# Running the experts of a decoder layer in two groups of streams, with PSUM banks as one pool

**Profiler page.** One profiled execution on the slowest core, in us unless ns is written; L12 is line 12 of the kernel. 1 busy time (PEld: TensorE's weight loads), 2 busy tenths in 40 slices (PEclk: granted clock), 3 DMA queues, 4 the chain that ended last, 5 costly groups with the idle time before them and its releaser, 6 DMA issues.

```text
span 141.6 us, 2759 instructions; the slowest of 8 cores (140.0 to 141.6 us)
## 1 busy us (share of the span) xinstructions
PE 130.0 (92%) x917; PEld 96.5 (68%) x917; DVE 92.7 (65%) x303; ACT 87.1 (62%) x194; POOL 73.1 (52%) x124
## 2 busy tenths in 40 slices
PE   6899989999999999899989888879999999999950
PEld 2666746676667888788746454358899889889940
DVE  5067677988989598878999791361765514523782
ACT  2766878768969865975868478667733431322281
POOL 8663889694952927030847337519305347243301
PEclk9999999999999999999999999999999888899998
DMA  3765020297690000000000000000000000000002
GB/s 76 170 135 124 20 64 2 74 292 283 147 312 8 0 5 0 0 0 7 0 0 0 5 0 2 0 0 5 0 0 0 0 5 0 0 0 2 0 0 74
DMA packets 6967, 6.41 MB, mean 45 GB/s; under 512 B 1127, under 2 KB 6698, under 8 KB 6698
## 3 DMA queue, kind: packets, MB, share of 16 engines
q1 hardware_dynamic: 6248, 5.82, 15.3%
q10 hardware_dynamic: 706, 0.43, 1.0%
HBM read 4.93 MB, written 0.26 MB: 37 GB/s over the span
## 4 chain that ended last, share of the span: by engine, by line
PE 71%; DVE 13%; ACT 4%; SPq 3%; issue 3%; DMA 2%; POOL 1%; DVEq 0%
PE bank L752 10%; PE bank L596 6%; DVE negmax L1017 5%; PE bank L642 5%; PE bank L690 5%; PE bank L694 5%; PE bank L620 5%; PE bank L691 5%; PE bank L654 4%; PE bank L595 4%; PE bank L569 3%; PE bank L637 3%; PE bank L605 3%; DMA feat<-feat_cols 2%; PE bank L624 2%
## 5 line engine op out<-in xcount | busy, mean ns | idle before, releaser
L1017 DVE TENSOR_REDUCE negmax<-bank 128x4 f32<-128x512 f32 x48 | 30.8, 682 | 4.1 <-PE bank L596 3.8
L884 ACT ACTIVATE PT<-bank 128x512 f32<-128x512 f32 x48 | 26.0, 596 | 7.2 <-PE bank L620 4.1
L1261 POOL TENSOR_SCALAR_AFFINE_SELECT PT<-PT 128x512 f32<-128x512 f32 x32 | 19.7, 640 | 8.5 <-ACT PT L884 8.5
L1171 DVE TENSOR_TENSOR G<-sg,bank 128x512 f32<-128x512 f32 x14 | 9.6, 687 | 15.6 <-PE bank L694 12.7
L928 ACT ACTIVATE sg<-bank 128x512 f32<-128x512 f32 x14 | 8.3, 596 | 17.4 <-PE bank L694 17.4
L752 PEld LDWEIGHTS bank<-w_f,G 128*128 128x128 f32 x128 | 16.5, 203 | 0.7 <-DVE G L1196 0.2
L752 PE MATMUL bank<-w_f,G 128*128 128x128 f32 x128 | 16.9, 287 | 0.0
L596 PE MATMUL bank<-KD,Qs 128*128 128x512 f32 x32 | 16.9, 582 | 0.0
L777 ACT ACTIVATE Qs<-bank 128x512 fp32r<-128x512 f32 x24 | 14.0, 597 | 4.5 <-PE bank L605 2.6
L1279 POOL TENSOR_TENSOR rs_post<-rs_post,tab 128x2 f32<-128x2 f32 x8 | 5.7, 710 | 19.2 <-DVE rs_post L1088 19.2
L1354 POOL TENSOR_TENSOR acc<-acc,yw 128x512 f32<-128x512 f32 x5 | 6.4, 1272 | 13.0 <-DVE yw L1178 13.0
(11 more groups left out here) (188 smaller groups left out, 294.8 us busy)
## 6 DMA issues: line engine op xcount, KB each, us to landing
w_f<-w_in SPq DMA_DIRECT2D x1, 2048.0 KB, 10.8
KCD<-KC SPq DMA_DIRECT2D x16, 64.0 KB, 2.5
w_f<-w_in SPq DMA_DIRECT2D x1, 1024.0 KB, 7.8
XLT<-xT_in SPq DMA_DIRECT2D x4, 64.0 KB, 3.3
CLT<-cT_in SPq DMA_DIRECT2D x4, 64.0 KB, 3.2
XL<-x SPq DMA_DIRECT2D x4, 64.0 KB, 3.1
Wckv<-w_crosskv ACTq DMA_DIRECT2D x1, 128.0 KB, 3.9
b_rows<-bias_out SPq DMA_DIRECT2D x1, 128.0 KB, 2.6
```

What stands on the lines that cost most here:

```text
L884: nc.scalar.activation(PT[turn(n)][c][:, :], bT[c % 2][:, :], ACT.Exp, scale=SCALE).then_inc(exp_done, 1)
L1017: V.tensor_reduce(negmax[turn(n)][:, c, :], v3(bS[c % 2][:, :], P), AX.X, ALU.max, negate=True).then_inc(s_max, 1)
L1261: G_.affine_select(out=pt, in_=pt, pattern=[[0, 4], [1, P]], compare_op=ALU.is_ge, fill=0.0, base=0, channel_multiplier=-1).then_inc(causa ...
```

**Old kernel.**

| what | value |
|---|---|
| time, median of 3 runs | 141.62 us (141.61 to 141.89) |
| span of the profiled execution (core 3) | 141.6 us |
| spans of the 8 cores | 140.0 to 141.6 us |
| PE busy | 130.0 us (92%), 917 matmuls |
| DVE busy | 92.7 us (65%), 303 instructions |
| ACT busy | 87.1 us (62%), 194 instructions |
| POOL busy | 73.1 us (52%), 124 instructions |
| chain that ended last, by engine | PE 71%, DVE 13%, ACT 4%, issue 3% |
| mean granted TensorE clock of the core | 0.977 |

**Task.**

```python
x = _layernorm(x + self_attn(x))                 # 16 query heads, 4 key heads, head size 8, causal, inner layer norm
x = _layernorm(x + cross_attn(x, ctx_1024))      # 16 heads, no mask
x = _layernorm(x + ffn(x))

def ffn(x):
    # first a causal attention with rotary positions: x = x + attn(rmsnorm(x)) @ wo.T
    h = _rmsnorm(x, ln2_w).reshape(-1, HID)
    logits = jnp.einsum('th,eh->te', h, gate_w)
    topw, topi = jax.lax.top_k(softmax(logits), TOPK)            # TOPK = 2 of E = 8
    wfull = ...                                                  # topw over its sum, at topi
    for e in range(E):
        g = jax.nn.silu(h @ w1.T) * (h @ w3.T)                   # FFN = 256
        out = out + jnp.einsum('tf,hf->th', g, w2[e]) * wfull[:, e:e + 1]
    return x + out
```

**Change tried.**

- The experts are done in two groups of two streams (GROUP = 2), 256 columns a matmul: group A for streams 0 and 1, whose stages stand in the tables among those of steps 14 and 15 (ROPE of streams 2 and 3), and group B for streams 2 and 3. Both halves (w1 and w3) of a unit lie in one PSUM bank.
- Group A takes Silu as tanh: ACT makes tanh(a/2), DVE makes (tanh + 1) * a, and a second DVE operation multiplies by the other half; the routing weights of that group are halved. Group B keeps ACT's Silu and one DVE operation.
- The router, the weighing and the adding are done by group; the last norm and the store of streams 0 and 1 are done while group B runs, and only streams 2 and 3 are left for the end.
- The last CROSS step comes after two ROPE steps.
- PSUM banks are one pool: a table gives each matmul output a bank, and a matmul waits until the bank has been read as many times as there were outputs in it before.
- Some small buffers are doubled (rec, On, OnT, st_in, mv_in, rs_in, square), the split of the experts' weights in high and low parts is all in the tables, and all four tables have new orders. There are 30 single matmuls of zeros ("warm") in the tables, where there were 16 and 4 "fill", beside the 5 at the start and 2 at the end of the attention.

```diff
-EARLY_SPLIT = 3
-EARLY_ROUTED = 2
-EARLY_UP = 2
 FUSED = 2
-LAST_UNITS = 2
+GROUP = 2
...
-ORDER = ((SELF, 0), (SELF, 1), (CONTEXT, 0), (SELF, 2), (CONTEXT, 1), (SELF, 3),
-         (CONTEXT, 2), (CROSS, 0), (CONTEXT, 3), (CROSS, 1), (CROSS, 2), (CROSS, 3),
-         (ROPE, 0), (ROPE, 1), (ROPE, 2), (ROPE, 3))
...
+ORDER = ((SELF, 0), (SELF, 1), (CONTEXT, 0), (SELF, 2), (CONTEXT, 1), (SELF, 3), (CONTEXT, 2), (CROSS, 0),
+         (CONTEXT, 3), (CROSS, 1), (CROSS, 2), (ROPE, 0), (ROPE, 1), (CROSS, 3), (ROPE, 2), (ROPE, 3))
...
+        "C1.12 A3.14 C1.13 C2.12 A3k.14 C3.12 C2.13 warm.12 C3.13 E1.11 A4a.14 A1.15 E1.12 A4b.14 A2.15 upA.0 upA.1 upA.2 upA.3 "
+        "router.0 A5.14 A3.15 upA.4 B1a.14 A3k.15 B1b.14 upA.5 A4a.15 A4b.15 downA.0 upA.6 B2.14 A5.15 downA.1 upA.7 B1a.15 "
+        "B1b.15 C1.14 upA.8 upA.9 upA.10 upA.11 C2.14 B2.15 C3.14 downA.2 C1.15 upA.12 downA.3 C2.15 upA.13 C3.15 downA.4 "
+        "upA.14 upA.15 E1.14 E1.15 downA.5 downA.6 upB.0 router.1 upB.1 upB.2 upB.3 upB.4 downB.0 downB.1 upB.5 upB.6 upB.7 "
+        "downA.7 upB.8 downB.2 downB.3 upB.9 upB.10 upB.11 upB.12 upB.13 downB.4 downB.5 upB.14 upB.15 warm.28 downB.6 downB.7 "
+        "warm.24 warm.14",
...
+BANKS = ("0000111223 3345567012 3475012735 0712640576 4152643216 5432164005 5732140652 3410562713 4022764103 "
+         "5271035642 0731546620 7335142260 7344265110 0766551420 7556432710 5664712666 4052640527 6140527160 "
...
+def bank_table():
+
+    made = [o for token in ORDERS["PE"].split() for o in outputs_of(token)]
+    return dict(zip(made, (int(d) for d in BANKS.replace(" ", ""))))
+
+
+def times_read(table):
+
+    count, held = {}, {}
+    for output, bank in table.items():
+        count[output] = held.get(bank, 0)
+        held[bank] = count[output] + (output[0] != "warm")
+    return count
...
+        def is_read(*output):
+
+            return bank_read[table[output]], read_before[output] + 1
...
-        rec = sb("rec", [P, 4, 4])
-        On = sb("On", [P, P])
-        OnT = sb("OnT", [P, P])
+        rec = pair("rec", [P, 4, 4])
+        On = pair("On", [P, P])
+        OnT = pair("OnT", [P, P])
...
+            def take(*output):
+
+                if read_before[output]:
+                    pe.wait_ge(read_sem(*output), read_before[output])
+                return bank(*output)
...
+            def up(g, u):
 
                 e, f = u // FC, u % FC
-                if f == 0:
-                    pe.wait_ge(w13_split, e + 1)
+                tokens = tokens_of[g]
+                pe.wait_ge(w13_split, e + 1)
+                if u == 0:
+                    for j in streams_of[g]:
+                        pe.wait_ge(*is_read("E1", step_of(ROPE, j)))
+                both = take(("upA", "upB")[g], u)
                 for w in range(2):
-                    o = up_banks(u)[w][:, tokens]
-                    if u >= 3:
-                        pe.wait_ge(g_done, u - 1)
+                    o = both[:, H * w:H * w + H]
...
+            def down(g, e, j, out):
+
+                for f in range(FC):
+                    t = mm(out, G[(FC * e + f) % 4][:, cols(j)], w2_f[:, (e * FC + f) * P:(e * FC + f + 1) * P],
+                           start=(f == 0), stop=(f == FC - 1))
+                return t
...
+            def tanh_a(u):
+
+                act.wait_ge(up_done[FIRST], u + 1)
+                if u >= 2:
+                    act.wait_ge(gated_done, u - 1)
+                nc.scalar.activation(sg[u % 2][:, tokens_of[FIRST]], bank("upA", u)[:, 0:H], ACT.Tanh, scale=0.5).then_inc(act_done[FIRST], 1)
+
+            def silu_b(u):
+
+                act.wait_ge(up_done[SECOND], u + 1)
+                if u >= 2:
+                    act.wait_ge(*is_read("upB", u - 2))
+                nc.scalar.activation(sg[u % 2][:, tokens_of[SECOND]], bank("upB", u)[:, 0:H], ACT.Silu).then_inc(act_done[SECOND], 1)
...
+            def mix_a(u):
+
+                dve.wait_ge(act_done[FIRST], u + 1)
+                if u >= 2:
+                    dve.wait_ge(*is_read("upA", u - 2))
+                V.scalar_tensor_tensor(gated[u % 2][:, :], sg[u % 2][:, tokens_of[FIRST]], 1.0, bank("upA", u)[:, 0:H], ALU.add, ALU.mult
+                                       ).then_inc(gated_done, 1)
+
+            def gate_a(u):
+
+                dve.wait_ge(gated_done, u + 1)
+                if u >= 4:
+                    dve.wait_ge(y_ready[FIRST], (u - 4) // FC + 1)
+                V.tensor_tensor(G[u % 4][:, tokens_of[FIRST]], gated[u % 2][:, :], bank("upA", u)[:, H:2 * H], ALU.mult
+                                ).then_inc(read_sem("upA", u), 1)
+
+            def gate_b(u):
+
+                dve.wait_ge(act_done[SECOND], u + 1)
+                if u >= 4:
+                    dve.wait_ge(y_ready[SECOND], (u - 4) // FC + 1)
+                V.tensor_tensor(G[u % 4][:, tokens_of[SECOND]], sg[u % 2][:, tokens_of[SECOND]], bank("upB", u)[:, H:2 * H], ALU.mult
+                                ).then_inc(read_sem("upB", u), 1)
+
+            def weigh(name, g, e):
+
+                r = pair_of(g)
+                dve.wait_ge(wr_done[g], 1)
+                dve.wait_ge(y_ready[g], e + 1)
+                if e >= 2:
+                    dve.wait_ge(acc_done[g], e - 1)
+                V.tensor_tensor(yw[e % 2][:, r, :], v3(bank(name, e)[:, 0:H], P), Wr[:, r, e:e + 1].to_broadcast([P, GROUP, P]), ALU.mult
+                                ).then_inc(read_sem(name, e), 1)
...
+            def early_stats(_):
+
+                dve.wait_ge(acc_done[FIRST], E)
+                for j in streams_of[FIRST]:
+                    V.bn_stats(st_f[:, j, :], acc[:, j, :]).then_inc(early_st, 1)
+                dve.wait_ge(early_st, GROUP)
+                for j in streams_of[FIRST]:
+                    V.bn_aggr(mv_f[:, j, :], st_f[:, j, :]).then_inc(early_st, 1)
+                dve.wait_ge(early_st, 2 * GROUP)
+                V.tensor_scalar(std_f[:, 0:GROUP, :], mv_f[:, 0:GROUP, 1:2], EPS, None, ALU.add).then_inc(early_st, 1)
+
+            def early_norm(_):
+
+                dve.wait_ge(early_rs, 1)
+                for j in streams_of[FIRST]:
+                    V.tensor_scalar(fin[:, j, :], acc[:, j, :], mv_f[:, j, 0:1], rs_f[:, j, :], ALU.subtract, ALU.mult
+                                    ).then_inc(early_done, 1)
...
+            def add_share(name, g, e):
+
+                r = slice(GROUP * g, GROUP * g + GROUP)
+                pool.wait_ge(*is_read(name, e))
+                if e:
+                    pool.wait_ge(acc_done[g], e)
+                else:
+                    pool.wait_ge(x23_done, GROUP * (g + 1))
+                src = acc[:, r, :] if e else v3(X23[:, tokens_of[g]], P)
+                G_.tensor_tensor(acc[:, r, :], src, yw[e % 2][:, r, :], ALU.add).then_inc(acc_done[g], 1)
...
+            dve.wait_ge(acc_done[SECOND], E - FUSED)
+            for j in streams_of[SECOND]:
+                dve.wait_ge(y_ready[SECOND], E - 1)
+                V.scalar_tensor_tensor(fin[:, j, :], bank("downB", E - FUSED)[:, cols(j - GROUP)], Wr[:, j, E - FUSED:E - FUSED + 1], acc[:, j, :],
+                                       ALU.mult, ALU.add).then_inc(fin_st, 1)
+            for i, j in enumerate(streams_of[SECOND]):
+                dve.wait_ge(y_ready[SECOND], E + i)
+                dve.wait_ge(fin_st, GROUP + i if i else 1)
+                V.scalar_tensor_tensor(res_f[:, j - GROUP, :], bank("downB", LAST, i)[:, 0:P], Wr[:, j, LAST:LAST + 1], fin[:, j, :], ALU.mult, ALU.add
+                                       ).then_inc(fin_st, 1)
+                dve.wait_ge(fin_st, GROUP + 2 * i + 1)
+                V.bn_stats(st_f[:, j, :], res_f[:, j - GROUP, :]).then_inc(fin_st, 1)
+            for i, j in enumerate(streams_of[SECOND]):
+                dve.wait_ge(fin_st, GROUP + 2 * i + 2)
+                V.bn_aggr(mv_f[:, j, :], st_f[:, j, :]).then_inc(fin_aggr, 1)
+            dve.wait_ge(fin_std, 1)
+            V.reciprocal(rs_f[:, 2:4, :], std_f[:, 2:4, :]).then_inc(fin_rs, 1)
+            dve.wait_ge(fin_rs, 1)
+            for j in streams_of[SECOND]:
+                V.tensor_scalar(fin[:, j, :], res_f[:, j - GROUP, :], mv_f[:, j, 0:1], rs_f[:, j, :], ALU.subtract, ALU.mult
                                 ).then_inc(fin_done[j], 1)
...
```

More of the change, by code:

```diff
@@ L123, in turn, with group_of, outputs_of @@
 def turn(n):
-    return stream_of(n) % 2
+    if kind_of(n) == CONTEXT:
+        return stream_of(n) % 2
+    return sum(kind_of(m) != CONTEXT for m in range(n)) % 2
 def before(n):
     return max((m for m in range(n) if kind_of(m) != CONTEXT), default=None)
+def group_of(stream):
+    return stream // GROUP
+def outputs_of(token):
+    name, n = token.split(".")
+    n = int(n)
+    k = kind_of(n) if n < STEPS and name[0] in "ABC" else None
+    if name == "fold":
+        return [("fold", 0), ("fold", 1)]
+    if name == "A1":
+        return [("xT", n)] if k in (CROSS, ROPE) else []
+    if name == "A3k":
```

(198 more changed lines are left out.)

493 lines of the change are left out of this document (167 added, 326 removed), and 69 rows, old and new, of the table ORDERS.

**Outcome.** New time over old: 0.983, so faster.

The kernel after the change takes 139.41 us (median of 4 runs, 139.13 to 139.45) where the kernel before takes 141.62 us: ratio 0.983, 95% interval 0.982 to 0.985, 2.2 us faster.

What follows compares the result with a forecast made beforehand. DVE was taken to limit group A, from 83 to near 112 us; group B's remaining 16 us bring PE to 128, the end about 7 to 135, plus 1 for handovers and throttle: 136.0 us, 8 in 10 between 131.5 and 140.5.

Steps and rivals of the forecast that it cites:

- PE bounds the experts' loop: Kernel before, from about 100 to 134.29 us: PE alone is the chain, 36.3 us of matmuls and downs at full clock.
- the change takes no PE work away: Whole change: no PE work is removed; group A, 18.2 us, is put beside the last two attention steps.
- the first two streams are ready near 83 us: Start of group A: its two streams were expected ready near 83 us, from where DVE's work was counted.
- DVE limits group A (12 + 17 us): From 83 us: DVE has 12 us of the last attention steps and 17 us of group A, and sets group A's end.
- group A ends near 112 us: End of group A: near 112 us, from DVE's estimated work after 83 us.
- PE's 18 us of group A and 8 us of attention leave room for the first of group B: From 83 to 112 us: PE's 18 and about 8 us fit beside DVE's work, with room for group B's first work.
- PE is through at 128 us: After group A: group B's remaining 16 us of PE work bring PE to 128 us.
- the end costs about 7 us: After PE's work: the last norm, for two streams, costs about 7 us, giving 135 us.
- denser PE work may bring the throttle earlier: Clock: already 0.81 in 110 to 120 us before, it might fall earlier; covered within the 1 us added.
- 1 us for handovers and throttle: Last term of the sum: 1 us added to 135 us for handovers and for the throttle.
- The base line: Kernel before, as the sum's basis: PE alone until 134.29 us, then 7.3 us of last norm and store.
- The other side: In-order queues: group A's DVE work delays attention by its full 17 us, PE waits, end near 143 us; slower 0.10.

**Why the prediction was right in its direction and wrong in its size.**

The forecast was 136.0 us (131.5 to 140.5); measured were 139.41 us, faster by 2.2 us and not by 5.6 us. The way was right, the size was not.

**The main cause of the measured outcome.** The overlap that the change is made of brings almost nothing net, and the gain is for the larger part the shorter end. In the profiled executions, with a core of the kernel before that kept its full clock, the experts' work between the attention's last result and the last downs shrank from 34.0 to 19.2 us, 14.8 us less. But the attention's last result comes at 112.2 instead of 98.3 us, 13.9 us later. That leaves 0.9 us. The stretch from the last downs to the end is 1.5 us shorter (6.3 for 7.8 us), as only two streams' norm and store are left for it. Together these are 2.4 us; the times differ by 2.2 us. With group A's stages moved behind the attention the kernel took 156.9 us, and its attention still ended at 108.9 us: some 9 to 10.6 of the 13.9 us come with the new orders themselves, which bring the first two streams forward (ready at 85.3 us, where the first of the four was ready at 93.0 us before) and hold the last two steps back so that group A has something to run beside. At 83 us DVE had done 59.9 us of work, 40 of 48 row maxima, where the kernel before had done 64.9 us and 46. PE had only 2.3 us idle and 1.5 us of fillers from 83 to 97.8 us in the kernel before. Those gaps were closed, and the attention was longer for it. Which part of the new orders costs the time, the order of the steps, the order of the stages or the pool of banks, stays open.

**That the clock is part of the gain:** it isn't, though the profile before suggests it. The slowest core of that execution ran at 0.81 from 110 to 125 us, and its span was 141.6 us; core 0 ran at 1.00 there and spanned 140.1 us, which is what the kernel before usually spans.

**That PE bounds the experts' loop, and that the change takes no PE work away:** right. Group B, with the last three downs of group A, is 20.6 us of full PE (111.9 to 132.5 us).

**That the first two streams are ready near 83 us:** right to 2 us (85.3 us).

**That DVE limits group A (12 + 17 us):** wrong. With the first of group A's two vector operations on 8 of 256 columns, 3.5 us less work in the 14 that the trace shows, the kernel took 139.35 us, the same time as the kernel after. DVE was busy for 23.5 and PE for 28.7 of the 28.9 us from 83 us to the last E1. PE was no pure limit either: with 3.7 us of group A's matmuls left out, the time fell by 1.6 us only (137.83 us). The chain of the last two attention steps, which ends at 108.9 us with nothing of group A in it, is close behind; that it is what held the time up there is argued and not shown.

**That group A ends near 112 us, that PE's 18 us of group A and 8 us of attention leave room for the first of group B ahead of that, and that PE is through at 128 us:** the first number came out, by luck, as its reason (DVE) was wrong; the room wasn't there, and this is the step that failed. Of PE's 28.7 us up to the last E1, 11.2 us are group A's ups (96 of 0.117 us) and about 5 us its downs; the rest, some 12 us, is attention and router, priced at 8 us. So three downs of group A (0.89 us each) were still to do, and nothing of group B was done: its first matmul waits for the last stream's E1, and that came at 112.2 us. The last downs start at 131.4 us, 3.4 us later than 128 us.

**That the end costs about 7 us:** right within 0.7 us; it took 6.3 us from the start of the last downs to the end.

**That denser PE work may bring the throttle earlier (inside 1 us for handovers and throttle):** it didn't come in the kernel after. In the profiled execution of the kernel before the granted clock, full until then, was 0.81 from 110 to 125 us on cores 2 and 3 and to 116 us on cores 4 to 7, neither of its two levels, after PE had been full since 98 us; on cores 0 and 1 it stayed at 1.00 until PE's work was done. In the kernel after PE was full from 83 to 133 us, and no slice ahead of the last shows less than full; the 8 cores' means are 0.995 to 1.000. The Trainium skill, in "TensorE: Matmul & The Clock Gate", section "Seeing it yourself", speaks of a limiter that takes a die to 13/16 of the clock once three of its cores run dense matmuls. The 0.81 before agrees with that ratio; cores 0 and 1 of the same die, at 1.00 beside it, and the kernel after, at full clock with all cores in the same dense work, do not, and the measurement decides. Why it stayed away is open: each kernel has one profiled execution, and the usual runs of the kernel before, with no core span above 140.2 us, don't show its cost either.

**The base line.** The sum was made from a profiled execution with a span of 141.6 us and was handed in as a time, since the time was 141.62 us. The time is 1.7 us more than the span of the slowest core, in the kernel before (141.7 with 140.0) and after (139.4 with 137.7). The usual span of the kernel before is 140.0 us; that one execution was longer by the lower clock. So 136.0 us was a span: it missed by 1.7 us in the sum (3.4 us for PE's end, less 0.7 us at the end of the kernel and the 1.0 us set aside for handovers and throttle, which wasn't used) and by another 1.7 us in the base.

**The other side, that the coupled queues let group A's work hold up the attention, by up to DVE's full 17 us, to 143 us:** a delay of nearly that size came (13.9 us), but mostly from another cause. With group A's work behind the attention 10.6 us of it were still there, so coupling is 3.3 us of it, 5.0 us at most if the clock that was lost in that run is counted.

**What to carry to other kernels.**

Moving work into a stretch with gaps is worth the idle time of the engine that bounds both parts, counted in real work and without fillers, and no more: here PE's gaps of some 4 us beside attention (2.3 us idle, 1.5 us of fillers), not the 18 us that were moved. Then see whether the schedule that makes room still has as much work done when the moved part begins; compare the busy sums of both kernels up to that point. And put a profiled span beside the spans of the timed runs, and the slowest core beside one at full clock, before a sum is built on it.

**What was not expected of the hardware.**

- Taking a vector operation away made the kernel 1.5 us slower (140.96 us), because it was also what set a buffer free; ACT waited 4.3 us for the next reader.
- Without the 27 matmuls of zeros that stand in PE's order ahead of group B the kernel took 2.0 us longer (141.46 us). The clock fell to 0.50 in parts of the attention (means of 0.81 in 10 to 15 us and 0.89 in 55 to 70 us, where it is 1.00 with them), and the runs spread over 1.9 us where those of the kernel after spread over 0.3 us.
- In one execution of the kernel before, two cores of a die ran the experts' loop at 0.81 for 15 us, while the other two cores of the die stayed at 1.00. It cost 1.5 us of span. The kernel after kept PE full for 50 us at 1.00; that its smaller matmuls (256 columns for 512) are the reason isn't shown.
